# A graph layer and a slice-attention layer on one core: rows of x in triples of tiles, MLP layers by a table of batches

## What was changed

x is loaded and goes through its layernorm and the x half of the first layer in 16 triples of tiles (and one last tile), one triple to a batch, loaded in batches 0 to 15 and done by batch 19 of the edge stage, instead of 24 pairs. From batch 21 on a table gives to each batch, but for 29, one whole layer of a 512-node tile (both output halves at once), or one triple of the third layer: 11 first, 10 second layers, 7 triples. These take the banks 4 and 5 or 6 and 7 in turn. A first layer waits for the sums of the batches up to the second one before its own, where it waited for its own trip's sums up to one batch back. The seven triples take their residual add and statistics in the edge stage as well; the nine others and the last tile come behind it. w3 is loaded into the buffer of w1a (before it came with the end of the ring). The statistics land in one buffer for all tiles, without a copy of the mean, and a residual no longer waits for GpSimd. GpSimd adds b_out in place to x_sb, VectorE adds the projection in place as well, and the results are stored from x_sb in triples, with no staging buffer.

```diff
-X_TRIPS = 13
-
-H1E_AT = {10: 0, 11: 1, 13: 2, 15: 3, 16: 4, 18: 5, 19: 6, 20: 7, 22: 8, 23: 9, 24: 10}
-H2_AT = {12: 0, 14: 1, 15: 2, 17: 3, 18: 4, 20: 5, 21: 6, 22: 7, 23: 8, 24: 9}
-H1E_TILES = len(H1E_AT)
-H2_TILES = len(H2_AT)
+X_TILES = 3
+X_TRIPS = 10
 TRIPS = 25
 
-H1E_RUNS = ((0, 10, 2), (2, 13, 1), (3, 15, 2), (5, 18, 3), (8, 22, 3))
+
+L1_AT = {21: 0, 22: 1, 26: 2, 30: 3, 33: 4, 36: 5, 39: 6, 41: 7, 44: 8, 46: 9, 49: 10}
+L2_AT = {23: 0, 24: 1, 28: 2, 32: 3, 35: 4, 38: 5, 42: 6, 43: 7, 47: 8, 48: 9}
+L3_AT = {25: 0, 27: 1, 31: 2, 34: 3, 37: 4, 40: 5, 45: 6}
+L1_TILES = len(L1_AT)
+L2_TILES = len(L2_AT)
+L3_TRIPLES = len(L3_AT)
+
...
+
+def bank_of(b):
+
+    return 4 + 2 * (b % 2)
...
-    with eng.Fori(2, TWOS // UNROLL) as i:
+    with eng.Fori(2, X_TRIPS - 2) as i:
         trip(i, 2, P, "x")
-    for i in range(TWOS // UNROLL, TRIPS):
-        trip(i, 4, P if i < FOURS // UNROLL else LAST_P, "x" if i <= X_TRIPS else "")
+    for i in range(X_TRIPS - 2, TRIPS):
+        trip(i, 2 if i < TWOS // UNROLL else 4, P if i < FOURS // UNROLL else LAST_P, "x" if i < X_TRIPS else "")
...
+                if isinstance(b, int) and b == 2 * X_TRIPS + 1:
+                    sp.wait_ge(h1x_psum, TRIPLES + 1)
+                    sp.dma_start(w3_sb[:, :, :], w3.rearrange("(k p) n -> p k n", p=P)).then_inc(w3_in, 16)
...
-            sp.wait_ge(win_psum, CHUNKS - 2)
-            sp.dma_start(w3_sb, w3.rearrange("(k p) n -> p k n", p=P)).then_inc(w3_in, 16)
...
+            def add_l3(i, n, bank):
+                rows = tiles_of(i * X_TILES, n)
+                found = ps[:, bank:bank + (n + 1) // 2, :].rearrange("p b (t f) -> p (b t) f", f=F)[:, 0:n, :]
+                return dve.tensor_tensor(rows, rows, found, ALU.add)
+
+            def stats(i, n, bn_sem, bn_seen, mv_sem):
+                for a in range(n):
+                    dve.bn_stats(bn6[:, a, :], of_tile(i * X_TILES + a)).then_inc(bn_sem, 1)
+                dve.wait_ge(bn_sem, bn_seen)
+                dve.tensor_copy(carrier[:, :], bn6[:, 0, 0:1])
+                for a in range(n):
+                    dve.bn_aggr(mv2[:, bass.ds(i * X_TILES + a, 1), :].rearrange("p a c -> p (a c)"),
+                                bn6[:, a, :]).then_inc(mv_sem, 1)
+
+            def residual(step, i, n, bank):
+
+                dve.wait_ge(l3_psum, step + 1)
+                add_l3(i, n, bank).then_inc(x2_ready, 1)
+
+            def residual_stats(step, i, n, seen):
+                dve.wait_ge(x2_ready, step + 1)
+                if seen > n:
+                    dve.wait_ge(mv2_ready, seen - n)
+                stats(i, n, bn2_done, seen, mv2_ready)
...
-                if isinstance(i, int) and i in H1E_AT:
-                    dve.wait_ge(h1x_ready, 4 * (H1E_AT[i] + 1))
-                    add_h1e(H1E_AT[i], h)
+                if isinstance(b, int) and b in L1_AT:
+                    dve.wait_ge(h1x_ready, 2 * (TRIPLES + 1))
+                    add_h1e(L1_AT[b], bank_of(b))
+                if isinstance(b, int) and b in L3_AT:
+                    dve.wait_ge(xb3_ready, TRIPLES + 1)
+                    residual(L3_AT[b], L3_AT[b], X_TILES, bank_of(b))
...
+            def banks_free(b):
+
+                if b < 2 * X_TRIPS + 4:
+                    pe.wait_ge(h1x_ready, 2 * (TRIPLES + 1))
+                if b - 2 in L1_AT:
+                    pe.wait_ge(h1e_added, 2 * L1_AT[b - 2] + 3)
+                elif b - 2 in L2_AT:
+                    pe.wait_ge(h2_ready, 2 * L2_AT[b - 2] + 2 + H2_CREDIT)
+                elif b - 2 in L3_AT:
+                    pe.wait_ge(x2_ready, L3_AT[b - 2] + 1)
+
+            def hidden_ready(i):
+
+                pe.wait_ge(h2_ready, 2 * -(-((i + 1) * X_NODES) // (4 * P)) + H2_CREDIT)
...
+                        ln_transposes(b - 2, X_TILES if before(b, TRIPLES + 2) else 1)
+                if isinstance(b, int) and b in L1_AT:
+
+                    pe.wait_ge(w1b_in, 16)
+                    pe.wait_ge(groups_added, sums_ahead(b * 2 - 2, groups) + CREDIT)
+                    banks_free(b)
+                    for m in range(KF):
+                        first_layer_edges(L1_AT[b], m, bank_of(b)).then_inc(h1e_psum, 1)
+                if isinstance(b, int) and b in L2_AT:
                     pe.wait_ge(w2_in, 16)
-                    pe.wait_ge(h1_ready, j + 1)
-                    if j == 0:
-                        pe.wait_ge(h1e_added, 2 * 2 + 1)
-                    elif j == 1:
-                        pe.wait_ge(h1x_ready, 2 * (X_PAIRS + 1))
-                    else:
-                        pe.wait_ge(h2_ready, H2_CREDIT + 2 * (j - 1) + h + 1)
-                    last = second_layer(j, h, h2_banks(i)[h], 4 * P)
-                    if h == KF - 1:
-                        last.then_inc(l2_psum, 1)
-                if isinstance(i, int) and i in H1E_AT:
-
-                    j = H1E_AT[i]
-                    pe.wait_ge(w1b_in, 16)
-                    pe.wait_ge(h1e_added, 2 * j + 1)
-                    if j == 2:
-                        pe.wait_ge(h2_ready, H2_CREDIT + 2)
-                    if h == 0:
-                        pe.wait_ge(groups_added, sums_ahead(b * 2, groups) + CREDIT)
-                    first_layer_edges(j, h).then_inc(h1e_psum, 1)
+                    pe.wait_ge(h1_ready, L2_AT[b] + 1)
+                    banks_free(b)
+                    for m in range(KF):
+                        last = second_layer(L2_AT[b], m, ps[:, bank_of(b) + m, :], 4 * P)
+                    last.then_inc(l2_psum, 1)
+                if isinstance(b, int) and b in L3_AT:
+                    pe.wait_ge(w3_in, 16)
+                    hidden_ready(L3_AT[b])
+                    banks_free(b)
+                    third_layer(L3_AT[b], X_TILES, bank_of(b)).then_inc(l3_psum, 1)
                 turn(b, h, groups)
                 if isinstance(b, int) and b == 1:
                     rest_of_table()
...
+            def third_layer(i, n, bank):
+                for a in range(n):
+                    for k in range(KF):
+                        nodes = hid[:, k, i * X_NODES:i * X_NODES + n * P]
+                        last = mm(ps[:, bank + a // 2, (a % 2) * F:(a % 2 + 1) * F],
+                                  lhsT=nodes if n == 1 else of_triple(nodes, a), rhs=w3_sb[:, k, :],
+                                  start=(k == 0), stop=(k == KF - 1))
+                return last
...
-            def full_layer3(i, parity):
-                layer3(i, i, 4, L3_BANKS[parity])
+            def full_layer3(i, bank):
+                hidden_ready(i)
+                third_layer(i, X_TILES, bank).then_inc(l3_psum, 1)
...
+            i = L3_TRIPLES
+            pe.wait_ge(h2_ready, 2 * L2_TILES + H2_CREDIT)
+            full_layer3(i, 4)
             layer2(MLP_CHUNKS - 2, 4 * P, [ps[:, m, :] for m in range(KF)])
             pe.wait_ge(groups_added, CREDIT + ALL_SUMS)
-            pe.wait_ge(h1e_added, 2 * H1E_TILES + 1)
+            pe.wait_ge(h1e_added, 2 * L1_TILES + 1)
             for m in range(KF):
-                first_layer_edges(MLP_CHUNKS - 1, m).then_inc(h1e_psum, 1)
+                first_layer_edges(MLP_CHUNKS - 1, m, 6).then_inc(h1e_psum, 1)
             for m in range(KF):
-                first_layer_edges(MLP_CHUNKS, m, n=1, bank=2).then_inc(h1e_psum, 1)
-            pe.wait_ge(w3_in, 16)
-            pe.wait_ge(h2_ready, 2 * H2_TILES + H2_CREDIT)
-            full_layer3(0, 0)
+                first_layer_edges(MLP_CHUNKS, m, 2, n=1).then_inc(h1e_psum, 1)
+            pe.wait_ge(x2_ready, i + 1)
+            full_layer3(i + 1, 4)
+            fold_transposes()
             pe.wait_ge(h1e_added, 2 * MLP_CHUNKS + 1)
-            full_layer3(1, 1)
-            fold_transposes()
-            pe.wait_ge(h2_ready, 2 * (H2_TILES + 1) + H2_CREDIT)
+            full_layer3(i + 2, 6)
+            pe.wait_ge(h2_ready, 2 * (MLP_CHUNKS - 1) + H2_CREDIT)
             layer2(MLP_CHUNKS - 1, 4 * P, [ps[:, m, :] for m in range(KF)])
-            full_layer3(2, 0)
-            full_layer3(3, 1)
+            pe.wait_ge(x2_ready, i + 2)
+            full_layer3(i + 3, 4)
             fold_weights()
-            pe.wait_ge(h2_ready, 2 * (H2_TILES + 2) + H2_CREDIT)
+            pe.wait_ge(x2_ready, i + 3)
+            full_layer3(i + 4, 6)
+            pe.wait_ge(h2_ready, 2 * MLP_CHUNKS + H2_CREDIT)
             layer2(MLP_CHUNKS, P, [ps[:, 0, m * P:(m + 1) * P] for m in range(KF)])
-            full_layer3(4, 0)
-            full_layer3(5, 1)
             fold_biases()
-            for i in range(6, MLP_CHUNKS - 2):
-                full_layer3(i, i % 2)
+            pe.wait_ge(x2_ready, i + 4)
+            full_layer3(i + 5, 4)
+            pe.wait_ge(x2_ready, i + 5)
+            full_layer3(i + 6, 6)
             pe.wait_ge(h2_ready, 2 * (MLP_CHUNKS + 1) + H2_CREDIT)
-            layer3(MLP_CHUNKS - 2, MLP_CHUNKS, 1, 3)
-            layer3(MLP_CHUNKS - 1, MLP_CHUNKS - 2, 4, L3_BANKS[0])
```

(96 more changed lines are left out.)

265 lines of the change are left out of this document (119 added, 146 removed).

## The computation

```python
agg = jax.ops.segment_sum(edge_attr, dst, num_segments=6250)
h = relu(concat([layernorm(x), agg], -1) @ W1 + b1)     # 512 -> 256: "first layer", x half and edge half
h = relu(h @ W2 + b2)                                    # "second layer"
x = x + h @ W3 + b3                                      # "third layer"
n = layernorm(x)
sw = softmax(((n @ W_x + b_x) @ W_slice + b_slice) / temp)   # 8 heads x 64 slices
token = einsum(n @ W_fx + b_fx, sw) / (sum(sw) + 1e-5)   # over all rows; small attention on 8 x 64 tokens
x = x + einsum(attention(token), sw) @ W_out + b_out
```

## Baseline

| what | value |
|---|---|
| median of 3 runs | 662.82 us (662.17 to 663.62) |
| profiled execution, its own time | 664.69 us |
| its span | 662.9 us |
| PE / PEld / DVE / ACT / POOL busy | 603.0 / 363.2 / 397.8 / 286.3 / 242.5 us |
| DMA moved | 133.97 MB |
| edge loads | 84 x 1024 KB, 62 x 256 KB |
| x loads | 24 x 256 KB |

### One profiled run, no edit

How to read it: one execution, slowest core, us unless ns; L and a number is a source line. 1 busy time by engine, 2 the same in 40 slices (tenths; PEclk the granted TensorE clock), 3 DMA queues, 4 the chain that set the end, 5 groups by cost and what they waited for, 6 DMA issues and landing times.

```text
span 662.9 us, 11901 instructions
## 1 busy us (share of the span) xinstructions
PE 603.0 (91%) x3497; PEld 363.2 (55%) x3497; DVE 397.8 (60%) x1102; ACT 286.3 (43%) x424; POOL 242.5 (37%) x329
## 2 busy tenths in 40 slices
PE   5777778799999899999998799999999999899997
PEld 2454555556644344443797444444444444788886
DVE  6745444455455555452588888888888888322221
ACT  5234444455422223232200244545545545777773
POOL 3243444434200000000122556666666665334441
PEclk9799999999999999999999999999999999999999
DMA  8999999999999999991100134334333334021121
GB/s 308 365 399 383 385 408 408 400 386 387 347 364 386 385 385 378 374 341 51 41 7 0 32 65 79 64 64 78 63 68 74 63 67 88 20 79 70 73 79 70
DMA packets 107142, 133.97 MB, mean 202 GB/s; under 512 B 57595, under 2 KB 59601, under 8 KB 107109
## 3 DMA queue, kind: packets, MB, share of 16 engines
q1 hardware_dynamic: 106293, 133.29, 59.4%
q10 hardware_dynamic: 816, 0.26, 0.2%
HBM read 114.29 MB, written 6.40 MB: 182 GB/s over the span
## 4 chain that ended last, share of the span: by engine, by line
PE 66%; DMA 22%; DVE 5%; issue 3%; SPq 2%; POOL 1%; ACT 0%; DVEq 0%; POOLq 0%
DMA ring_mem<-edge_attr_in 22%; PE ps L1545 13%; PE ps L1454 13%; PE ps L1478 12%; PE ps L1218 10%; PE ps L1261 5%; PE ps L1255 5%; PE ps L1321 2%; PE ps L1439 2%; PE ps L1377 2%; DVE x_sb L1018 1%; DVE bn L1022 1%; PE ps L1249 1%; SPq L392 1%; SPq L398 1%
## 5 line engine op out<-in xcount | busy, mean ns | idle before, releaser
L1218 PE MATMUL ps<-ring_mem,side 128*32 128x256 f32 (+1 forms) x1596 | 104.6, 396 | 38.6 <-DMA ring_mem<-edge_attr_in 38.6
L942 DVE TENSOR_TENSOR big<-big,ps 128x64 f32 x319 | 70.8, 222 | 89.0 <-PE ps L1249 41.0
L1454 PE MATMUL ps<-ring_mem,xn 128*128 128x512 f32 x196 | 94.2, 603 | 1.0 <-DVE ring_mem L1103 0.7
L1478 PE MATMUL ps<-side,ring_mem 128*128 128x512 f32 x196 | 93.0, 597 | 1.9 <-ACT ring_mem L745 1.9
L1218 PEld LDWEIGHTS ps<-ring_mem,side 128*32 128x32 f32 (+1 forms) x1596 | 51.1, 113 | 76.9 <-issue 46.2
L702 ACT ACTIVATE side<-ps 128x512 f32<-128x512 f32 (+1 forms) x50 | 25.5, 511 | 122.3 <-PE ps L1218 122.2
L1545 PE MATMUL ps<-side,ring_mem 128*128 128x256 f32 x360 | 77.9, 379 | 0.0
L633 POOL TENSOR_TENSOR ring_mem<-ring_mem 128x512 f32<-128x512 f32 x48 | 66.0, 1376 | 30.0 <-DVE ring_mem L1103 30.0
L1545 PEld LDWEIGHTS ps<-side,ring_mem 128*128 128x128 f32 x360 | 68.4, 190 | 9.3
L760 ACT ACTIVATE ring_mem<-ring_mem 128x512 f32<-128x512 f32 x49 | 30.9, 630 | 92.2 <-POOL ring_mem L626 92.2
L810 ACT ACTIVATE ring_mem<-big 128x1024 uint16 (+1 forms) x45 | 60.8, 1360 | 15.5 <-PE ps L1545 15.5
(11 more groups left out here) (137 smaller groups left out, 812.7 us busy)
## 6 DMA issues: line engine op xcount, KB each, us to landing
ring_mem<-edge_attr_in SPq DMA_DIRECT2D x84, 1024.0 KB, 8.5
ring_mem<-edge_attr_in SPq DMA_DIRECT2D x62, 256.0 KB, 5.3
x_sb<-x_in SPq DMA_DIRECT2D x24, 256.0 KB, 5.7
result<-ring_mem SPq DMA_DIRECT2D x24, 256.0 KB, 2.0
big<-side SPq DMA_TRANSPOSE x49, 3.0
side<-L_gnn_W_in SPq DMA_DIRECT2D x2, 256.0 KB, 6.2
ring_mem<-L_ffn_W_x_in SPq DMA_DIRECT2D x2, 256.0 KB, 3.6
ring_mem<-L_ffn_W_out_in SPq DMA_DIRECT2D x1, 512.0 KB, 3.8
```

Of the source, the lines that this page charges most:

```text
L942: dve.tensor_tensor(win, win, found[:, :, q * WINDOW:(q + 1) * WINDOW], ALU.add).then_inc(groups_added, 1)
L1218: return mm(ps[q * WINDOW:(q + 1) * WINDOW, SUM_BANKS[h], col:col + F], lhsT=hot[0:parts, h * 2 + j, t, :], rhs=ring8[0:parts, h * 2 + j, ...
L1454: last = mm(ps[:, 4 + k, :], lhsT=xn[:, r, k * P:(k + 1) * P], rhs=soft[:, r, :], start=isinstance(t, int) and t == 3, stop=isinstance(t, ...
L1478: last = mm(ps[:, s % 2, :], lhsT=xn_t[:, s % 2, k, :], rhs=wc[:, k, :], start=(k == 0), stop=(k == KF - 1))
```

## Forecast, written ahead of the run

Loads with TensorE waiting, and TensorE at the end, bound the edge stage; TensorE and VectorE limit the stretch behind it. Sum: 662.8 - 17 - 1 = 645 us, 8 times in 10 between 637 and 654.

## Timing with the edit

Run time went down by 2.5%.

The changed kernel takes 646.1 us (median of 4 runs, 644.3 to 650.6), the kernel before 662.8 us (median of 4, 662.2 to 663.6): a ratio of 0.9749, 95% interval 0.971 to 0.9787, so it is faster by 16.7 us. The profiled execution took 645.15 us, its span is 643.4 us.

A forecast was written before the change was run, and what follows sets the result against it.

The forecast's parts named there:

- The stretch behind the edge stage: Third layer and VectorE's residuals up to the softmax stage: loses 21 of 49 tiles, shrinks by 17 us (14 to 20).
- The edge stage: Stage to about 303 us: takes 18.6 us more TensorE work into its waits, yet ends 1 us shorter, within 5 either way.
- the fall of the loads from 385 to 327 GB/s: Edge stage, 280 to 300 us: read, with TensorE busy all 20.00 us, as TensorE binding the stage's end.
- waits less: First layer in the edge stage's late part: said to wait less, helping absorb some 8 us more work; no own size.
- it makes room early for what comes late: Edge stage: x work in triples moves ahead into early slack, taking five batches, 10 us without the turning, off the late part.
- The strongest way to the other side: Edge stage: moved work finds no slack, stage ends 18.6 us later, handoffs add some 5 us, 669 us; slower given 0.07.
- The stores from x_sb and the projection: Stores from x_sb, and the projection that TensorE bounds: claimed to change nothing.

## Looking back

### Why the prediction was right in its outcome, and where its terms were off

The forecast was 645 us, in a range of 637 to 654; measured were 646.1 us. Its mechanism was that 21 of the 49 tiles of the third layer leave a stretch that TensorE and VectorE bound, for an edge stage in which TensorE waits for loads. The runs show this to be the main cause: with the seven triples alone taken back out of the edge stage the kernel took 659.2 us instead of 646.1, so their move is 13.1 of the 16.7 us.

Two terms of the sum were mis-sized, by 5.0 and 4.4 us, in opposite directions. That they nearly cancel, so that the total came within 1.1 us, is luck.

- The stretch behind the edge stage was to shrink by 17 us, 20 at most. In the profiles it shrank by 22.0 us, from 76.94 to 54.96. The forecast took 18.6 us off TensorE, which is what went (18.8 us less busy time), and then gave some back for handoffs. The handoffs got cheaper instead: TensorE's idle time there fell from 6.7 to 3.5 us. With all 16 triples behind the edge stage the stretch is 71.1 us in the profile, so 5.8 us of the 22.0 come from the new order without the move and 16.2 from the move. In the kernel before, VectorE and GpSimd set the pace of the stretch from 345 us on (3.7 to 3.9 us for a group of four tiles, TensorE's matmuls 3.5); with the new order alone TensorE runs 124 matmuls there without a wait, and 3.4 us of waits for VectorE and 1.5 us for ScalarE are gone. The missing wait for GpSimd and the missing copy of the mean have a part in it: with both put back the chain goes through VectorE and GpSimd again, and the stretch is 2.9 us longer in the profile, 1.7 us of it in matmuls at a low granted clock. By the kernel's time (647.9 us, ratio 0.9751 against 0.9749) their worth is not clear of noise, and which other part gives the rest is open.
- The edge stage was to be 1 us shorter, within 5. Its last window sum ends 3.4 us later (307.35 against 303.97 us). TensorE got 17.2 us more work there and lost 13.8 us of idle time. Without the triples the stage ends at 304.08 us, held for the most part by the loads: the chain of work that ended last goes through edge loads until 284 us. With seven, TensorE works without a wait for edges from 207 us to its end. Three triples at the late batches alone made the kernel 6.4 us faster than none (652.7 us), the first four alone 9.2 us (650.0 us), all seven 13.1 us: some 2.2 us each for the first few, wherever they stand, and 1.3 us each for the last three by the medians, a step that is within the noise of the runs. The idle time of TensorE from 160 us on tells the same more clearly: 14.8 us with no triple, 10.5 with three, 9.8 with four, 2.4 with seven. So the idle time of the late part is a common store, and seven triples about use it up; all but 1.8 of the 24.9 us of waits for edges that are left stand before 160 us, and the first triple starts at 170.

The prediction also took the fall of the loads from 385 to 327 GB/s between 280 and 300 us for a sign that TensorE binds the end of the stage. TensorE does bind it (the chain of work that ended last stays on it from 278 us), but the fall is no sign of it: the loads ran at 381 and 371 GB/s until 296 us, and then there were none left.

The step that was weighed worst is the wait of the first layers, to which the prediction gave half a sentence ("waits less") and no time of its own. In the new table a layer follows the window sums of its batch at once, and eight dependent adds on VectorE, 2.69 us for a batch, stand between a batch's turning and the moment at which the batch counts as added, while the next window sums take TensorE 1.9 us. With the wait put back to the batch just before, the kernel took 657.2 us instead of 646.1: nine waits, 11.6 us in all. The forecast came out because it assumed that TensorE would fill its idle time; the looser wait is what lets it.

The parts add up in the order in which the runs took them: with all else of the change, but the stricter wait and no triple of the third layer in the edge stage, 666.8 us, 4 us slower than the 662.7 us before; the looser wait takes off 7.6 us (659.2 us); the seven triples take off 13.1 us (646.1 us). In another order the wait may be worth more: 11.1 us with the seven triples in place, a difference within the noise. So x in triples and the table are together no gain without the looser wait. No run takes x in triples alone, but the traces show what the prediction argued, that it makes room early for what comes late. With the new order and no triple of the third layer in the stage, TensorE is idle for 23.3 us in the first 120 us, where it was 33.4, and for 14.8 us from 160 us on, where it was 8.5.

The strongest way to the other side, that the late batches stay TensorE's and none of the moved work finds slack (669 us), was wrong about the slack: of TensorE's 44.0 us of idle time in the stage without the triples, 12.8 are gone with them: 8.5 us of waits for edges and 5.0 of waits for ScalarE's copies went, and about 1 us of a wait for VectorE came in. Half of its picture did come true, in the last 100 us of the stage.

The stores from x_sb and the projection were to change nothing: all behind the first token sum takes 281.1 us, 282.0 before.

### What to carry to other kernels

Where a stage waits for loads and the one behind it is bound by an engine, move that engine's work forward, and count first how much idle time there is where the work will stand: here 20.5 us of moved matmuls cost the edge stage 3.3 us, and left 2.4 of 14.8 us of late idle time. Work that can run early, as the loads of x and what hangs on them, can be pulled ahead to free the late part. Before a stage is filled like this, look for short waits on another engine's chain of small dependent operations and price the chain by its span in the timeline, not by the mean times its count: eight adds of 0.22 us took 2.69 us, and one batch of slack in that wait was worth 7.6 us in the stage without the moved work and 11.1 us with it.

### What the runs showed of the hardware

A weight load that takes every third column takes longer, but the matmuls behind it keep their pace. All weight loads of the third layer in the changed kernel (mean 251 ns), beside those of the contiguous weights of the first layer (190 ns), both over the whole span:

```profile
L1356 PEld LDWEIGHTS ps<-w1a_sb,big 128*128 128x128 f32 x196 | 42.2, 251 | 5.3 <-issue 5.1
...
L1271 PEld LDWEIGHTS ps<-big,side 128*128 128x128 f32 x104 | 18.4, 190 | 22.7 <-issue 22.7
```

The last tile's columns are contiguous, and the shortest loads of L1356 take 190 ns too. In the kernel before, with every second column, they took 196 ns:

```profile
L1377 PEld LDWEIGHTS ps<-ring_mem,big 128*128 128x128 f32 x196 | 38.1, 196 | 6.4 <-DVE x_sb L1018 2.3 <-issue 0.5
```

The Trainium skill ("SBUF — State Buffer", section Door 1: The DMA port swizzle) says that SBUF has lines of 16 bytes and wants two accesses or more to a line for full rate. The trace agrees with that: floats 8 bytes apart are nearly as good as contiguous (196 against 190 ns), floats 12 bytes apart are not (251 ns). The matmuls do not slow down with it; in a run of 40 without a wait each takes 0.22 us, as in a run of 68 in the kernel before (14.85 us):

```profile
341.97 8.86 PE L1356 MATMUL ps<-w1a_sb,big 128*128 128x256 f32 x40
...
346.01 14.85 PE L1377 MATMUL ps<-ring_mem,big 128*128 128x256 f32 x68
```

A wait that the profile puts down to "issue" can be a real wait for another engine: of the stricter wait of the first layers the profile named no releaser in nine of nine cases with the triples in the stage, and VectorE's adds in three of eight without.

Once a wait cost more than itself. With the stricter wait of the first layers, the first layer behind the longest of the nine waits took 5.24 us instead of 3.67, and the granted clock between 269 and 272 us was 0.50, the 1.2 GHz level:

```profile
269.24 5.24 PE L1271 MATMUL ps<-big,side 128*128 128x512 f32 x8 [2.39 <-issue]
...
302.31 3.67 PE L1271 MATMUL ps<-big,side 128*128 128x512 f32 x8 [1.47 <-issue]
```

Behind each of the other eight waits the layer took 3.67 us; what decides it is open.
